# Shared expert of an attention and mixture-of-experts layer: joined tails, row tiles, and two steps placed in the mix stage

**Profiler page.** How to read it: one execution, slowest core, us unless ns; L and a number is a source line. 1 busy time by engine, 2 the same in 40 slices (tenths; PEclk the granted TensorE clock), 3 DMA queues, 4 the chain that set the end, 5 groups by cost and what they waited for, 6 DMA issues and landing times.

```text
span 1435.1 us, 32809 instructions
## 1 busy us (share of the span) xinstructions
PE 1381.9 (96%) x13432; PEld 684.7 (48%) x13433; DVE 860.5 (60%) x993; ACT 651.2 (45%) x1291; POOL 212.4 (15%) x381
## 2 busy tenths in 40 slices
PE   8898999999999999999999978999999999999998
PEld 4444344444444444444434234444446878778433
DVE  3377788888888888888888153765531111111243
ACT  2224778778778777777777721201011011010000
POOL 1101410000000000000003305000002333333100
PEclk9999999999999999999999998999999999999999
DMA  5426111111011111011113254401007999998511
GB/s 180 132 85 210 42 38 45 43 39 43 12 44 45 37 45 41 13 44 45 42 50 105 67 161 157 167 0 34 27 0 241 324 330 324 333 321 269 151 53 51
DMA packets 88873, 157.59 MB, mean 110 GB/s; under 512 B 10400, under 2 KB 32032, under 8 KB 88752
## 3 DMA queue, kind: packets, MB, share of 16 engines
q1 hardware_dynamic: 76528, 130.45, 28.9%
q0 software_dynamic: 5696, 12.78, 3.9%
q10 hardware_dynamic: 6528, 12.58, 2.3%
HBM read 119.80 MB, written 35.59 MB: 108 GB/s over the span
## 4 chain that ended last, share of the span: by engine, by line
PE 87%; issue 6%; ACT 3%; DVE 2%; DMA 1%; POOL 1%; SPq 0%; POOLq 0%; DVEq 0%
PE pair L754 15%; PE pair L707 14%; PE pair L771 13%; PE pair L1207 12%; PE pair L1437 11%; PE pair L1529 6%; PE pair L1447 6%; PE pair L451 4%; PE pair L933 2%; ACT probs L853 1%; DVE rowmax L829 1%; PE pair L432 1%; ACT o_sb L843 1%; PE pair L1426 1%; POOL num L916 1%
## 5 line engine op out<-in xcount | busy, mean ns | idle before, releaser
L829 DVE TENSOR_REDUCE rowmax<-pair 128x1 f32<-128x1024 f32 x512 | 603.3, 1218 | 80.8 <-PE pair L707 65.5
L853 ACT ACTIVATE probs<-pair 128x512 f32<-128x512 f32 x1024 | 535.8, 603 | 161.4 <-PE pair L771 160.1
L771 PE MATMUL pair<-Qa,Ka 99*32 99x512 bf16 x4096 | 407.1, 381 | 3.4 <-DMA Qa<-max_split 2.2
L707 PE MATMUL pair<-Ka,Qa 96*32 96x512 bf16 x3904 | 392.5, 382 | 0.0
L754 PE MATMUL pair<-probs,V_unit 128*32 128x512 f32 x2048 | 267.2, 595 | 5.8 <-ACT probs L853 3.7
L707 PEld LDWEIGHTS pair<-Ka,Qa 96*32 96x32 bf16 x3904 | 110.8, 96 | 177.0 <-DVE rowmax L829 81.8
L771 PEld LDWEIGHTS pair<-Qa,Ka 99*32 99x32 bf16 x4096 | 116.3, 97 | 162.5 <-ACT probs L853 77.1
L1207 PE MATMUL pair<-x1T,wsgu 128*128 128x512 f32 (+1 forms) x384 | 172.3, 604 | 0.2 <-DVEq L1619 0.2
L1437 PEld LDWEIGHTS pair<-xgT,wgu 128*128 128x128 f32 (+1 forms) x1536 | 162.7, 183 | 16.8 <-issue 15.3
L1437 PE MATMUL pair<-xgT,wgu 128*128 128x96 f32 (+1 forms) x1536 | 162.4, 266 | 1.2 <-ACT xgT L1471 1.2
L1207 PEld LDWEIGHTS pair<-x1T,wsgu 128*128 128x128 f32 (+1 forms) x384 | 69.1, 184 | 91.6 <-issue 91.2
(11 more groups left out here) (148 smaller groups left out, 840.8 us busy)
## 6 DMA issues: line engine op xcount, KB each, us to landing
wgu<-in_L_ffn_w_gate_up SPq DMA_DIRECT2D x32, 1408.0 KB, 9.3
wd<-in_L_ffn_w_down SPq DMA_DIRECT2D x32, 512.0 KB, 4.9
o_raw<-o_sb SPq DMA_DIRECT2D x32, 256.0 KB, 2.2
q_parts<-qk_split SPq DMA_DIRECT2D x48, 128.0 KB
Qa<-q_parts SPq DMA_DIRECT2D x32, 192.0 KB
wd<-in_L_ffn_w_down SPq DMA_DIRECT2D x32, 192.0 KB, 5.9
x_in<-in_L_attn_hidden_state SPq DMA_DIRECT2D x4, 1024.0 KB, 6.8
Qa<-q_parts SPq DMA_DIRECT2D x32, 128.0 KB
```

Source lines behind the costliest of these rows:

```text
L707: mm = nc.tensor.matmul(pair[n % 2][c:c + 32, half * 512:(half + 1) * 512], Qa[buf][0:KR, qb, h, qt * P + c:qt * P + c + 32], Ka[buf][0:KR ...
L771: mm = nc.tensor.matmul(bank(4 + (buf + n) % 3)[c:c + 32, :], Ka[buf][0:KM, kt * P + c:kt * P + c + 32], Qa[buf][0:KM, qb, h, :], start=Tr ...
L829: nc.vector.tensor_reduce(rowmax[qb][:, n:n + 1], tile[:], AX.X, ALU.max).then_inc(s_reduced, 1)
L853: nc.scalar.activation(probs[s % 2][:, h, :], bank(4 + (buf + n) % 3), ACT.Exp).then_inc(exp_done, 1)
```

**Starting point.**

| | us |
|---|---|
| time, median of 3 runs (1434.07 to 1435.74) | 1434.95 |
| profiled execution: its time / its span | 1436.86 / 1435.1 |
| TensorE busy with matmuls | 1381.9 (96%) |
| VectorE / ScalarE busy | 860.5 (60%) / 651.2 (45%) |
| gate/up matmuls, 384 records | 172.3 busy |
| shared down matmuls, 192 records | 88.6 busy |
| granted TensorE clock, 855.00 to 864.15 us | 0.64 |
| granted TensorE clock, 910.00 to 926.75 us | 0.84 |
| granted TensorE clock, 926.75 to 1083.00 us | 1.00 |

**Task.**

```python
x  = layernorm(x + attention(x) @ Wo + bo)        # called x1 in the kernel
# routed part: 32 experts, 6 of them per token, 96 slots per expert, width 352
logits = x @ gate_w.T                             # group top-3, softmax, top-6, slots by cumulative count
out = scatter_add(topk_w * expert(x[slots]))
# shared part
gs, us = split(x @ ws_gate_up, 2, axis=-1)        # ws_gate_up: 512 x 1408, gate columns, then up columns
out = out + (silu(gs) * us) @ ws_down             # ws_down: 704 x 512
x  = layernorm(x + out)
```

**Patch.** The 64 tail columns of gate and of up are laid side by side in the weight tile, so that the sixth step of a block is one product of 128 columns: gate in the lower 64 partitions, up in the upper 64. ScalarE and VectorE then work on the odd and on the even token tiles apart, so that the hidden tail of even tiles lies in partitions 0 to 63 and that of odd tiles in 64 to 127. The tail of `ws_down` is loaded twice, into both halves. The finish stage does five full matmuls for each of two token tiles and then the two tails in two row tiles. Steps 0 and 1 of gate/up run in the mix stage after half b = 0, on banks 6 and 7, and the first two projections of half b = 1 follow them. The routing tables move two steps later, the slot rows one step.

```diff
-FIRST_TABLE_STEP = 4
+FIRST_TABLE_STEP = 6
+AHEAD = 2
...
+        def hid(blk, f):
+            if blk > 0:
+                return s_hid[blk][:, f, :]
+            return hid_first[:, f, :] if f < AHEAD else s_hid[0][:, f - AHEAD, :]
+
+        def gate_bank(blk, f):
+            return bank(6) if blk == 0 and f < AHEAD else bank(f % 2)
+
+        def up_bank(blk, f):
+            return bank(7) if blk == 0 and f < AHEAD else bank(2 + f % 2)
...
-            sp.dma_start(wsgu[:], ws_gate_up.rearrange("(c p) n -> p c n", p=P)).then_inc(w2_loaded, 16)
+            for col, off, n in ((0, 0, full * P), (full * P, SI, full * P), (2 * full * P, full * P, TAIL),
+                                (2 * full * P + TAIL, SI + full * P, TAIL)):
+                sp.dma_start(wsgu[:, :, col:col + n],
+                             ws_gate_up[:, off:off + n].rearrange("(c p) n -> p c n", p=P)).then_inc(w2_loaded, 16)
...
-            sp.dma_start(wsd[0:SI - full * P, full, :], ws_down[full * P:SI, :]).then_inc(w2_loaded, 16)
+            for row in (0, TAIL):
+                sp.dma_start(wsd[row:row + TAIL, full, :], ws_down[full * P:SI, :]).then_inc(w2_loaded, 16)
...
         def mix_tensor(pe):
...
                     if t + 2 < 2 * BT:
                         project_next(b, t + 2)
-                    elif b + 1 < NB:
-                        project_next(b + 1, t + 2 - 2 * BT)
                     turn_tile(2 * b + t // BT, t // BT, t % BT)
...
+                if b == 0:
+                    for f in range(AHEAD):
+                        gate_up(pe, 0, f)
+                    for t in range(2):
+                        project_next(1, t)
...
+        def gate_up(pe, blk, f):
+            f0, step = f * P, NSF * blk + f
+            pe.wait_ge(s_hidden, step + 1)
+            if f == NSF - 1:
+                for c in range(HC):
+                    last = nc.tensor.matmul(gate_bank(blk, f), wsgu[:, c, 2 * f0:2 * f0 + P], x1T[blk][:, c, :],
+                                            start=(c == 0), stop=(c == HC - 1))
+                last.then_inc(s_gate, 1)
+            else:
+                if step == 1:
+                    pe.wait_ge(s_silu, 1)
+                for dst, off, done in ((gate_bank(blk, f), 0, s_gate), (up_bank(blk, f), (NSF - 1) * P, s_up)):
+                    if step == 1 and off > 0:
+                        pe.wait_ge(s_hidden, 3)
+                    for c in range(HC):
+                        last = nc.tensor.matmul(dst, wsgu[:, c, off + f0:off + f0 + P], x1T[blk][:, c, :],
+                                                start=(c == 0), stop=(c == HC - 1))
+                    last.then_inc(done, 1)
...
         def shared_tensor(pe):
             for blk in range(NBLK):
-                for f, (f0, fn) in enumerate(SFT):
+                for f in range(AHEAD if blk == 0 else 0, NSF):
                     step = NSF * blk + f
...
+                    gate_up(pe, blk, f)
-                    if step == 1:
+                    if step == AHEAD + 1:
                         route_tensor(pe)
...
+        def odd_even(ap):
+            return [ap.rearrange("p (t n) -> p t n", n=P)[:, r::2, :] for r in range(2)]
...
         def shared_silu(act, blk, f):
+            if f == NSF - 1:
+                for r in range(2):
+                    nc.scalar.activation(odd_even(s_sig[f % 2][TAIL * r:TAIL * r + TAIL, :])[r],
+                                         odd_even(gate_bank(blk, f)[0:TAIL, :])[r], ACT.Silu).then_inc(s_tails, 1)
...
         def shared_hidden(dve, blk, f):
+            if f == NSF - 1:
+                dve.wait_ge(s_tails, 2 * blk + 2)
+                nc.vector.tensor_tensor(odd_even(hid(blk, f)[0:TAIL, :])[0], odd_even(s_sig[f % 2][0:TAIL, :])[0],
+                                        odd_even(gate_bank(blk, f)[TAIL:P, :])[0], ALU.mult).then_inc(s_evens, 1)
+                nc.vector.tensor_tensor(odd_even(hid(blk, f)[TAIL:P, :])[1], odd_even(s_sig[f % 2][TAIL:P, :])[1],
+                                        odd_even(gate_bank(blk, f)[TAIL:P, :])[1], ALU.mult).then_inc(s_hidden, 1)
+                return
...
         def shared_vector(dve):
...
-                    if step == TABLES_MADE + 2:
+                    if step == TABLES_MADE + 1:
                         slot_rows(dve)
...
         def finish_tensor(pe):
-                for f, (f0, fn) in enumerate(SFT):
-                    last = nc.tensor.matmul(bank(DOWN_BANKS[t % 8]), s_hid[blk][0:fn, f, tok], wsd[0:fn, f, :],
-                                            start=(f == 0), stop=(f == NSF - 1))
-                last.then_inc(s_down, 1)
+            for t0 in range(0, TT, 2):
+                for t in (t0, t0 + 1):
...
+                    for f in range(NSF - 1):
+                        nc.tensor.matmul(bank(DOWN_BANKS[t % 8]), hid(blk, f)[:, tok], wsd[:, f, :],
+                                         start=(f == 0), stop=False)
+                for t in (t0, t0 + 1):
+                    blk, tok, row = t // BT, slice(t % BT * P, t % BT * P + P), t % 2 * TAIL
+                    nc.tensor.matmul(bank(DOWN_BANKS[t % 8]), hid(blk, NSF - 1)[row:row + TAIL, tok],
+                                     wsd[row:row + TAIL, NSF - 1, :], start=False, stop=True,
+                                     tile_position=(row, 0)).then_inc(s_down, 1)
```

More of the change, by code:

```diff
@@ L57 @@
 NSF = len(SFT)
+TAIL = SI % P
 SLOT_EXPERTS = 2
 GE = 4
-FIRST_TABLE_STEP = 4
+FIRST_TABLE_STEP = 6
+AHEAD = 2
 FP, FR = 2, 4
@@ L181, in build @@
         x_res = [sb(f"x_res{k}", [P, BT, H], F32, st3) for k in range(2)]
+        hid_first = sb("hid_first", [P, AHEAD, BLK], F32, st3)
+        s_sig = [sb(f"s_sig{k}", [P, BLK], F32, st3) for k in range(2)]
         st3.close()
@@ L191, in build @@
         sb("x1T_rest", [P, 25 * P], F32, st4)
-        s_hid = [sb(f"s_hid{blk}", [P, NSF, BLK], F32, st4) for blk in range(NBLK)]
-        s_sig = [sb(f"s_sig{k}", [P, BLK], F32, st4) for k in range(2)]
+        s_hid = [sb(f"s_hid{blk}", [P, NSF if blk > 0 else NSF - AHEAD, BLK], F32, st4) for blk in range(NBLK)]
         st4.close()
@@ L299, in build @@
         s_silu = sem("s_silu")
+        s_tails = sem("s_tails")
+        s_evens = sem("s_evens")
         s_hidden = sem("s_hidden")
@@ L918, in mix_piece @@
                 pool.wait_ge(res_loaded[k], 16 * b + 16)
-                pool.wait_ge(w2_loaded, 80)
+                pool.wait_ge(w2_loaded, 16 * 8)
                 nc.gpsimd.tensor_tensor(x_res[k][:, i - HC, :], x_res[k][:, i - HC, :], bo_bc[:], ALU.add).then_inc(res_ready, 1)
@@ L987, in mix_tensor @@
                 turn_logits(b, 1)
+                if b == 0:
[3 more added lines that the diff above has]
+                        project_next(1, t)
         def mix_vector(dve):
             dve.sem_inc(pre_done, 2 * BT)
+            dve.sem_inc(s_hidden, 2)
             dve.sem_inc(logit_kept, 1)
@@ L1016, in mix_vector @@
                                       bank(5)[:, 0:2 * BT * E].rearrange("p (t e) -> p t e", t=2 * BT)).then_inc(logit_kept, 1)
+                if b == 0:
+                    for f in range(AHEAD):
+                        shared_hidden(dve, 0, f)
         def mix_scalar(act):
@@ L1060, in mix_scalar @@
                                       x1_out[k][:]).then_inc(x1_stored[k], 16)
+                    if blk == 1:
+                        for f in range(AHEAD):
+                            shared_silu(act, 0, f)
         def route_masks(pool):
@@ L1138, in route_vector @@
                                     ALU.subtract).then_inc(r_diff, 1)
-            shared_hidden(dve, 0, 0)
+            shared_hidden(dve, 0, AHEAD)
             dve.wait_ge(r_exp, 1)
@@ L1150, in route_vector @@
             link(nc.vector.tensor_tensor(facts[:, :, :, 4], r_gt[:], facts[:, :, :, 3], ALU.subtract))
-            shared_hidden(dve, 0, 1)
+            shared_hidden(dve, 0, AHEAD + 1)
             dve.wait_ge(counts_done, 1)
@@ L1170, in route_scalar @@
         def route_scalar(act):
-            shared_silu(act, 0, 0)
+            shared_silu(act, 0, AHEAD)
             act.wait_ge(r_diff, 1)
@@ L1192, in shared_sync @@
             load_wd(sp, 0, 0)
-            sp.wait_ge(s_up, NSF * 2)
+            sp.wait_ge(s_gate, NSF * 2)
             load_wgu(sp, 1, 1)
             load_wd(sp, 1, 1)
+        def gate_up(pe, blk, f):
[16 more added lines that the diff above has]
+                    last.then_inc(done, 1)
         def shared_tensor(pe):
@@ L1260, in onehots @@
               .then_inc(hot_ready, 1)
+        def odd_even(ap):
+            return [ap.rearrange("p (t n) -> p t n", n=P)[:, r::2, :] for r in range(2)]
         def shared_silu(act, blk, f):
-            fn = SFT[f][1]
             act.wait_ge(s_gate, NSF * blk + f + 1)
             act.wait_ge(s_hidden, NSF * blk + f + 1)
-            nc.scalar.activation(s_sig[f % 2][0:fn, :], bank(f % 2)[0:fn, :], ACT.Silu).then_inc(s_silu, 1)
+            if f == NSF - 1:
```

(33 more changed lines are left out.)

**Estimate beforehand.** TensorE was taken to set the time wherever the change touches, the other engines waiting for it. Gains of 15 + 10 + 7 less 4.5 us made about 28 us, so 1407 us, with a range of 1401 to 1416.

**Outcome.** New time over old: 0.9900, so faster.

| | before | changed |
|---|---|---|
| time, median, us | 1434.51 (1433.84 to 1435.74, 4 runs) | 1420.22 (1418.38 to 1421.20, 4 runs) |
| profiled execution: time / span, us | 1436.86 / 1435.1 | 1418.38 / 1416.7 |
| TensorE busy with matmuls, us | 1381.9 | 1358.8 |

The ratio is 0.9900, with a 95% interval of 0.9887 to 0.9912: the kernel gained 14.3 us, half of the forecast. The two profiled executions lie 18.4 us apart, since the one before was slower than its median and the one after the fastest of its four. The 4 us between the two numbers are the spread between executions of one kernel.

The account below looks back on a forecast made before the run.

Parts of the forecast that it names:

- joined tails: Gate/up: each of four blocks drops 8 TensorE records, 3.5 us, and a switch of tile shape; about 15 us gained.
- two steps placed in the mix stage's gap: Mix stage: ends 3 to 4 us later than 909.99, with 13.9 us less to do behind it; 10 us gained.
- down tails side by side: Finish stage: a pair takes about 9.8 us, not 11.06; 10 us less, about 3 us lost at the end, 7 gained.
- given back: Experts start 2 to 3 us late, perhaps 1 us of slow matmuls, VectorE's routing chain may hold step 6 1 us; 4.5 us.
- the 4.4 us from table copy to issue: Before the experts: 4.4 us from the table copy to the end of the first gather's issue, plus the flight.
- switches of tile shape: Gate/up: each of four blocks drops one switch besides its 8 records, within the about 15 us of the tails.

**Why the prediction was right in direction and wrong in size.**

The forecast was 1407 us, 28 us gained: 15 from joined tails, 10 from two steps placed in the mix stage's gap (the 9.16 us in which TensorE waited for GpSimd), 7 from down tails side by side, less 4.5 given back. Measured were 1420.2 us, 14.3 gained. **The main cause is that the parts do not add up: the joined tails and row tiles alone gained 19.0 us (1415.9 us), the two steps ahead alone, with the later tables, gained 9.0 us (1426.1 us), and both together 14.3.** So 13.7 us are lost where the two meet.

Both parts shorten what TensorE has to do while VectorE works out the routing and the first gather is fetched, and with both it waits there. Waits and slow matmuls at these two places, beyond those of the kernel before, come to 13.4 us in the profile with both parts, to 2.0 us with the tails and row tiles alone and to 1.0 us with the steps alone, which is 10.4 of the 14.3 us that the profiles (18.4, 20.8 and 11.9 us gained) lose where the parts meet. The other 3.9 us lie ahead of these places: at the end of attention, in the mix stage and in how slowly gate/up began.

With the tails shortened, the steps placed ahead and the later tables that went with them cost 4.3 us rather than earned anything. It is not the steps alone that cost this: with the steps ahead kept and the tables one step earlier the kernel took 1414.6 us. That 19.0 and 9.0 add up to the forecast 28 is luck, as the forecast had 32 us for the parts before it took 4.5 off.

- **Step that failed: what is given back, forecast at 4.5 us** (the experts 2 to 3 us late, 1 us of slow matmuls, 1 us for VectorE's routing chain). The traces show 13.4 us in the same three places. TensorE waited 0.80 and 2.02 us for VectorE in steps 5 and 6, and 2 us of slow matmuls followed (15.70 us for 32 records, 13.73 in the gap). The experts started 7.0 us behind gate/up, 0.8 before, and their beginning was 2.4 us slower.
- Why VectorE holds step 6: its routing chain starts with the logits and takes about 28 us, from 914.9 to the product at 942.8 us. In the kernel before, TensorE had four full steps to run meanwhile; behind a short step 5 it needs 3.5 us less and arrives early. With step 5 at full length and the steps still ahead, the wait in step 6 was gone, and 0.94 us in step 5 was all that was left.
- Why the experts start late: the slot rows now follow step 22, and the joined step 23 lasts 3.5 us and not 7. The prediction counted the 4.4 us from table copy to issue, but its 2 to 3 us have no room for a gather that other transfers hold up. Its issue at 1068.76 us falls right behind that of the experts' weight loads at 1068.40 us, which wait for the end of gate/up, and its flight took 6.50 us. With those loads held until it had landed it took 3.19 us and the kernel 1416.2 us. With the tables one step earlier the gather was issued 6.5 us ahead of the end of gate/up, the wait was 1.77 us, and the kernel took 1414.6 us. The Trainium skill, "DMA: Bandwidth & Descriptors", section "Queues, rings and completion order", says that each DMA engine takes turns between the queues that have work for it, a packet at a time; the doubled flight agrees with that, though no run here shows single packets taking turns.
- **Joined tails, 15 us forecast.** Eight records less per block are 3.44 us each, 13.8 us. The 1.2 us beyond that, which the forecast put down to switches of tile shape, were not there: a step of two 64-column halves took 7.01 us before, a full one 6.97. The joined step also adds 0.9 us at the start of the experts, because silu and product follow it in sequence (1.76 us from the last matmul to the first expert with the steps back in place, 0.8 before).
- **Steps in the gap, 10 us forecast, right in itself.** The mix stage did 13.7 us more work and, from the last product of attention, took 2.2 us longer: 11.6 us gained, less than the waits and slow matmuls above took.
- **Down tails side by side, 7 us forecast, right.** The finish stage is 7.1 us shorter: 9.84 us a pair where it was 11.06, less the second tile's sum, norm and store at the end. With the tails one by one, each right behind its own tile's full products, the kernel took 1426.5 us, 6.3 us more, and a pair 11.08 us.
- **Not forecast:** the changed kernel's profile is 2.0 us late at the end of attention. Four transfers in place of one for the gate/up weights, and two for the doubled tail of the down weights, go with later loads of the first attention units (139.49 us against 128.85), but a run with one transfer for gate/up, 1418.8 us with a spread of 7 us, did not settle whether that is the reason. Where TensorE still waits for GpSimd, such a delay is taken up: with the two steps back, attention ended 1.7 us later than in the kernel before, and the wait for GpSimd ended at 864.28 us against 864.15. With the gap filled nothing takes it up.

The terms of the forecast add up to 27.5 us. In the profiles 18.4 us were gained, 9.1 less: 8.9 more given back than forecast, 1.2 for shape switches and 2.0 ahead of the mix stage, less 1.6 more gained in the gap and 1.2 because the gate/up matmuls behind the mix stage began less slowly (15.48 us for 32 records, 16.71 before), which makes 9.3. The other 4.1 us that the medians have gained less than the profiles (14.3 against 18.4) are spread between executions, of which no trace shows a cause.

**What to carry to other kernels.**

Two savings on the busiest engine may use the same slack of a side chain: here both moved TensorE closer to VectorE's routing results and to the first gather. Add up the gains only after drawing the side chain again with all parts of the change in it. When a short step becomes the last one of a stage, look at what must be ready behind it and which transfers that step's end triggers. With the slot rows behind the last step but one, TensorE waited 0.9 us for the experts where the last step took 7 us, and 7.0 us where it took 3.5.

**What the hardware did that I had not expected.**

An indirect gather of 96 rows took 6.50 us from issue to landing beside the weight loads (7.01 and 6.56 us in two more kernels) and 3.19 us without them.

The clock at the start of the experts does not follow the wait alone. The stretches of the first expert's gate/up, with busy times of the engines and the granted TensorE clock behind them, are in the changed kernel, behind a wait of 7.0 us,

```profile
1075.40:1084.00 8.60, 8.02 (x54) 7.73 (x55) 0.00 (x0) 0.49 (x1) 2.25 (x5) 0.66 1.04 331
```

with the tables one step earlier, behind a wait of 1.77 us,

```profile
1070.10:1078.40 8.30, 8.27 (x52) 8.28 (x52) 0.00 (x0) 0.08 (x1) 0.93 (x1) 0.62 1.04 360
```

and with the two steps back in place, behind a wait of 1.76 us,

```profile
1076.50:1082.00 5.50, 5.45 (x52) 5.32 (x52) 0.00 (x0) 0.24 (x2) 0.93 (x1) 1.00 1.05 369
```

The means of 0.66 and 0.62 lie between the lower level, 1.2 GHz, and the full 2.4 GHz, and the same 48 records took 7.24, 8.17 and 5.19 us. With the tables one step earlier the clock stood at 1.00 up to 1069.00 us, through the wait, and at 0.50, the lower level, from 1070.10 to 1074.00; with the two steps back it stayed at 1.00. So a wait of the same length once cost 3 us more and once nothing. Nor does one kernel repeat itself: the kernel with the down tails one by one is the changed kernel up to the finish stage, and behind a wait of 7.1 us these 48 records took 8.34 us in it, where the changed kernel took 7.24. The Trainium skill, "TensorE: Matmul & The Clock Gate", section "Part 1: The HAM clock gate", says that the clock follows recent activity and that the count of slow matmuls differs from run to run. The 7.24 and 8.34 us of the same matmuls agree with the second; what in the recent activity sets the two waits of 1.8 us apart, no trace here shows.
